# Spectral filter on one core: half of the mode sum moved from TensorE to VectorE

## What was changed

VectorE waits for a group's roots and adds the second half of them (two modes) to the first (two modes), in place; TensorE then sums two products for a group where it summed four, 8 for a batch instead of 16. VectorE copies the spectrum of group 1 behind the split instead of between the additions. Since group 1's spectrum then stays longer in its PSUM banks (2 and 3), the bins' sums go to bank 0 and the filler products behind them to bank 1.

```diff
-        e_bands = ps[:, 2, 0:NBINS]
+        e_bands = ps[:, 0, 0:NBINS]
...
                 pe.wait_ge(z_copied, b.at(2 * GROUPS, 2))
                 for g in range(GROUPS):
-                    pe.wait_ge(rooted, b.at(GROUPS, g + 1))
-                    for m in range(MG):
+                    pe.wait_ge(paired, b.at(GROUPS, g + 1))
+                    for m in range(MG // 2):
                         mm = nc.tensor.matmul(mag_sums, matrix["ident"], roots[g][:, HW_ * m:HW_ * m + HW_],
-                                              start=(g == 0 and m == 0), stop=(g == GROUPS - 1 and m == MG - 1),
+                                              start=(g == 0 and m == 0), stop=(g == GROUPS - 1 and m == MG // 2 - 1),
                                               skip_group_check=True)
                     mm.then_inc(modes_summed, 1)
...
-                keep_warm(3, 3)
+                keep_warm(3, 1)
...
-                for g in range(GROUPS):
+                def add_pairs(g):
+                    dve.wait_ge(rooted, b.at(GROUPS, g + 1))
+                    two = HW_ * MG // 2
+                    nc.vector.tensor_tensor(roots[g][:, 0:two], roots[g][:, 0:two], roots[g][:, two:2 * two],
+                                            ALU.add).then_inc(paired, 1)
+
+                add_squares(0)
+                copy_spectrum(0)
+                for g in range(1, GROUPS):
                     add_squares(g)
-                    if g < GROUPS - 2:
-                        copy_spectrum(g)
+                    add_pairs(g - 1)
+                add_pairs(GROUPS - 1)
...
-                for g in range(GROUPS - 2, GROUPS):
+                for g in range(1, GROUPS):
                     copy_spectrum(g)
```

More of the change, by code:

```diff
@@ L290, in spectral_filter @@
         rooted = sem("rooted")
+        paired = sem("pairs_of_modes_summed")
         modes_summed = sem("modes_summed")
```

## What the kernel has to compute

```python
x_proj = jnp.einsum('mc,bchw->bmhw', w_in, x)                  # 256 channels to 16 modes
fs = jnp.fft.fftshift(jnp.fft.fft2(x_proj, norm='ortho'), axes=(-2, -1))
mag = jnp.abs(fs)
mag_avg = mag.mean(axis=1)                                     # over the 16 modes
weighted = (mag_avg * high_mask).reshape(B, -1)
energy = jax.vmap(lambda w: jax.ops.segment_sum(w, bin_idx, num_segments=N_BINS))(weighted)
...  # smooth, take up to two peaks among the 180 angles
gain = ...  # 1.2 near a peak's angle, 0.8 elsewhere at high frequency, 1 at low
fs_enh = fs * gain[:, None, :, :]
x_enh = jnp.fft.ifft2(jnp.fft.ifftshift(fs_enh, axes=(-2, -1)), norm='ortho').real
out = jnp.einsum('cm,bmhw->bchw', w_out, x_enh)
return x + out
```

## Where the time went without the edit

| | before |
|---|---|
| time, median of 3 runs | 1424.78 us (1420.77 to 1427.46) |
| profiled execution, its own time | 1423.55 us |
| its span | 1421.7 us |
| TensorE products (PE) busy | 1190.7 us, 84% |
| VectorE (DVE) busy | 906.8 us, 64% |
| ScalarE (ACT) busy | 316.4 us, 22% |
| DMA queue q1, share of 16 engines | 97.4% |
| HBM traffic | 379 GB/s over the span |
| chain that ended last | PE 41%, DMA 35%, DVE 19%, SPq 2%, issue 2%, ACT 1% |

### Its profile

The page is one execution under the profiler, slowest core; times in us unless marked ns, Lnnn a source line. Parts: engine busy times, 40 slices in busy tenths (PEclk is TensorE's granted clock), DMA queues, the critical chain, the costliest instruction groups (busy, mean ns, idle before and its releaser), DMA issues.

```text
span 1421.7 us, 32316 instructions
## 1 busy us (share of the span) xinstructions
PE 1190.7 (84%) x14132; PEld 806.0 (57%) x14132; DVE 906.8 (64%) x1461; ACT 316.4 (22%) x833; POOL 0.2 (0%) x4
## 2 busy tenths in 40 slices
PE   7988878878798897888878788887988878888865
PEld 3565646656465564655646565564655546556454
DVE  0475775757747577575656757677466775757667
ACT  2221213222131221322212122221312213122110
POOL 0000000000000000000000000000000000000000
PEclk9999999999999999999999999999999999999998
DMA  9969999999999999999999999999999999999949
GB/s 360 376 248 401 403 390 391 365 391 387 407 395 381 395 370 415 384 393 396 378 394 402 384 393 372 392 381 412 387 359 401 375 417 387 385 398 383 417 173 379
DMA packets 144858, 540.93 MB, mean 380 GB/s; under 512 B 13008, under 2 KB 13392, under 8 KB 144592
## 3 DMA queue, kind: packets, MB, share of 16 engines
q1 hardware_dynamic: 144720, 538.87, 97.4%
HBM read 270.39 MB, written 268.44 MB: 379 GB/s over the span
## 4 chain that ended last, share of the span: by engine, by line
PE 41%; DMA 35%; DVE 19%; SPq 2%; issue 2%; ACT 1%; DVEq 0%
DMA x_slots<-in_x 21%; DMA out<-x_slots 13%; PE ps L482 11%; DVE x_slots L720 9%; PE ps L421 6%; PE ps L583 4%; PE ps L534 4%; PE ps L543 4%; PE ps L554 4%; PE ps L463 3%; PE ps L439 2%; SPq L348 2%; DVE spectrum L828 1%; PE ps L566 1%; PE ps L445 1%
## 5 line engine op out<-in xcount | busy, mean ns | idle before, releaser
L720 DVE TENSOR_TENSOR x_slots<-ps,x_slots 128x1024 f32<-128x1024 f32 x512 | 604.0, 1219 | 204.2 <-PE ps L482 204.2
L482 PE MATMUL ps<-room,w_out_sb 32*128 32x256 f32 x4096 | 298.9, 405 | 100.5 <-DVE x_slots L720 99.8
L421 PE MATMUL ps<-x_slots,w_in_sb 128*32 128x256 f32 x4096 | 277.8, 387 | 67.1 <-DMA x_slots<-in_x 65.7
L482 PEld LDWEIGHTS ps<-room,w_out_sb 32*128 32x128 f32 x4096 | 195.9, 187 | 189.3 <-issue 183.1
L421 PEld LDWEIGHTS ps<-x_slots,w_in_sb 128*32 128x32 f32 x4096 | 106.0, 109 | 169.4 <-DMA x_slots<-in_x 100.3
L612 ACT COPY projected<-ps 128x256 f32<-128x256 f32 x256 | 95.4, 373 | 449.2 <-PE ps L421 449.2
L445 PE MATMUL ps<-mats_sb 128*128 128x256 bf16 x1028 | 153.1, 275 | 4.3 <-DMA mats_sb<-in_mats 4.3
L463 PE MATMUL ps<-mats_sb,spectrum 128*128 128x128 f32 x1024 | 146.1, 286 | 4.6 <-DVE spectrum L828 4.6
L463 PEld LDWEIGHTS ps<-mats_sb,spectrum 128*128 128x128 f32 x1024 | 126.5, 194 | 32.3 <-issue 23.2
L439 PE MATMUL ps<-mats_sb,projected 128*128 128x128 f32 x512 | 111.7, 300 | 21.5 <-ACT projected L612 18.9
L445 PEld LDWEIGHTS ps<-mats_sb 128*128 128x128 bf16 x1028 | 90.8, 99 | 58.5 <-issue 42.8
(11 more groups left out here) (53 smaller groups left out, 562.2 us busy)
## 6 DMA issues: line engine op xcount, KB each, us to landing
out<-x_slots SPq DMA_DIRECT2D x512, 512.0 KB, 11.4
x_slots<-in_x SPq DMA_DIRECT2D x240, 1024.0 KB, 13.4
x_slots<-in_x SPq DMA_DIRECT2D x32, 512.0 KB, 12.4
bin_counts_sb<-in_bin_counts SPq DMA_DIRECT2D x1, 1150.5 KB, 18.0
mats_sb<-in_mats SPq DMA_DIRECT2D x1, 482.0 KB, 3.6
w_out_sb<-in_w_out_t SPq DMA_DIRECT2D x8, 16.0 KB, 11.2
theta_sb<-in_theta SPq DMA_DIRECT2D x1, 65.0 KB, 10.6
reach_sb<-in_reach SPq DMA_DIRECT2D x1, 65.0 KB, 11.4
```

Source lines behind the costliest of these rows:

```text
L421: mm = nc.tensor.matmul(pj[BAND * j:BAND * j + BAND, :], w_in_sb[:, k, :], xs[:, b.slot(t), k, 2 * W * rows:2 * W * rows + 2 * W], start=( ...
L482: mm = nc.tensor.matmul(expanded[n % 3][:, bank, columns], w_out_sb[rows, e, P * k:P * k + P], y_sb[block % 4][rows, :], start=True, stop= ...
L720: nc.vector.tensor_tensor(rows, expanded[n % 3], rows, ALU.add).then_inc(added, 1)
```

## A guess before measuring

The prediction took TensorE's product records as ending last in the spectrum stage, with DMA limiting what arrives: 0.9 us a batch, 14.5 us for 16, of which 10.5 us reach the end, giving 1414 us, range 1407 to 1423.

## Measured

Run time went down by 0.84%.

The changed kernel took 1411.75 us in the median of 7 runs (1408.51 to 1416.62), beside 1424.58 us (1420.77 to 1427.46, 7 runs) for the kernel before in the same runs. The ratio is 0.9916, with a 95% interval of 0.9893 to 0.9939: faster by 0.84%. The profiled execution took 1410.35 us with a span of 1408.6 us, 13.1 us less than before.

What follows compares the result with a forecast made beforehand.

Steps and rivals of the forecast that it cites:

- The stage gets 0.9 us shorter: Spectrum stage, last root to split: with half the products the split starts near 406.9 instead of 407.81, 14.5 us for 16.
- VectorE's addition of two modes to two costs 0.30 us: Spectrum stage, between last root and TensorE's last four records: VectorE's addition of 130 f32 elements takes about 0.30 us.
- The later copies of group 1's spectrum cost nothing: Behind the split: four copies of 1.43 us become six of 2.15, ending at 410.94, ahead of the next step at 411.25.
- DMA takes back a quarter to a third: Stores and loads behind the stage: only two thirds to three quarters of the 14.5 us, 10.5 us, reach the end.
- the stretch that the forecast named as room: At 424 to 428 us DMA has too little to do (328 GB/s, share 0.91), so earlier additions and stores fill a gap.
- The rival, 1428 us: DMA traffic takes back all the gain and six copies overrun the energy chain by some 0.2 us a batch; no separate chance.

## Afterwards

### Why the prediction was right, and what it sized wrongly

The main cause: TensorE was the last to end in the sum of the 16 modes' roots, and this sum lies on the chain that every batch waits for. Behind it come VectorE's split of the sum into bf16 parts, TensorE's products of the bins and their spread to all partitions. Times are counted from the last fold, VectorE's work on a batch's last tile ahead of the transform. The kernel before passed 32 product records there (two for each of 16 products), 0.115 us apart, as soon as TensorE was done with the transform (404.09 in the batch shown), and ended at 407.77, 1.9 us behind the end of the last root at 405.87. In the changed kernel only four of 16 records have to wait for the last root and its addition, and VectorE's idle time ahead of the split went from 2.39 to 0.75 us. With the number of products alone put back to 16, and VectorE's additions and new order kept, the kernel took 1426.49 us beside 1424.35, and the gain was gone.

- **The stage gets 0.9 us shorter.** Right: the split of the sum starts 10.96 us behind the last fold of a batch instead of 11.82, 0.86 us earlier, 13.8 us for 16 batches. The forecast had the last root in its place (9.46 us behind the fold in both), 1.01 us from its end to the split; the trace has 1.08 (403.02 to 404.10). For 16 batches it counted 14.5 us, 0.7 too many.
- **VectorE's addition of two modes to two costs 0.30 us.** Right: 0.29 to 0.30 us. The Trainium skill ("VectorE: DVE Perf Modes", "The TRN2 errata — SBUF-src ops pay a fixed extra latency per instruction") gives (N + 151)/0.96 ns for an f32 addition, an estimate of 293 ns for 130 elements and of 428 for 260; the page checks the formula at 512 and 2048 elements. The trace agrees: 0.29 to 0.30 us, and 0.42 to 0.43 for the addition of squares of 260.
- **The later copies of group 1's spectrum cost nothing.** Right, and they bring nothing either. The six copies take 2.10 us behind the split, and VectorE still idles 0.37 us for the spread afterwards. The new order alone, with 16 products, took 1423.51 us beside 1424.35. The changed kernel with the copies back in their old place took 1410.47 us, and the split was only 0.09 us later. The move frees a place in which VectorE had room.
- **DMA takes back a quarter to a third.** The forecast let two thirds to three quarters of the stage's gain reach the end, as DMA would take the rest. This term is the one that looks mis-sized. I forecast 10.5 us of 14.5; 12.8 us arrived by the medians and 12.0 (8.7 to 15.2) by the ratio, of 13.8 us that the stage gave up. The interval holds 10.5 as well, so this change alone does not show the term wrong; and the two errors, a stage sized 0.7 us too long and a share sized too small, would pull in opposite ways, which helps the total. Three other kernels ask the same. With the copies in their old place the chain gave up 12.3 us and the time fell by 12.4. With two steps of VectorE cut from the split of the kernel before it was 8.3 and 6.8 us. With steps added to the changed kernel's split, until its chain was 0.71 us longer a batch than that of the kernel before, and TensorE kept at work with filler products, it was 11.4 and 8.5 us. Over the four together 39.7 of 45.8 us arrived, 87%. I had read the DMA share of 1.03 with 418 GB/s as a full pipe behind the stage, and counted only the windows under that as room. But the share was 1.00 in both kernels over 15 batches while the rate rose from 386 to 390 GB/s. In the batches shown, the stretch that the forecast named as room (28 to 32 us behind the last fold) went from 328 to 373 GB/s and from a share of 0.91 to 0.97, as it said. The stretch right behind the fold has 322 GB/s at a share of 1.06 before and 310 at 0.98 in the changed kernel: it is slow in both, and not closed. Which stretches gave the rest is not shown. Whether DMA takes nothing or up to a third stays open, since each interval is wider than that difference. That DMA's throughput alone bounds the kernel is ruled out: cutting 0.52 us of VectorE's work a batch, with TensorE's products and DMA's traffic as before, made it 0.48% faster.
- **The rival, 1428 us: the six copies overrun the next step by 0.2 us a batch, and DMA takes back the rest of the gain.** It did not come about: VectorE idles 0.37 us behind the six copies, and 12.0 us arrived.

The windows right behind the fold, of the kernel before and of the changed one, and the changed one's stretch 28 to 32 us behind it (length, PE, PEld, DVE, ACT, POOL, granted clock, DMA share, GB/s):

```profile
396.00:400.00 4.00, 3.65 (x62) 3.36 (x61) 0.68 (x2) 1.52 (x3) 0.00 (x0) 1.00 1.06 322
```
```profile
393.00:397.00 4.00, 3.65 (x61) 3.35 (x61) 0.69 (x2) 1.37 (x3) 0.00 (x0) 1.00 0.98 310
...
421.00:425.00 4.00, 3.09 (x40) 2.17 (x35) 2.92 (x3) 0.37 (x1) 0.00 (x0) 1.00 0.97 373
```

### What to carry to other kernels

Where several engines work in a row on groups, look at what is still queued when the last input arrives, not at who is busiest: TensorE had 1.9 us of small products left behind the last root, and four additions of 0.3 us on VectorE, of which only the last stands behind the last root, bought 0.86 us of them. If such a stage lies once in every period of the chain, a DMA share close to 1 is no reason to write its gain off: here about 87% of what four kernels gave up or added arrived, with wide intervals. Check it by shortening or lengthening the chain at another engine. When a test adds a wait, look at TensorE's granted clock before you read the time.

### What the runs showed of the hardware that I had not expected

- Behind a gap of 2.10 us TensorE's granted clock fell, mostly to 0.50, in 11 of 16 batches of the profiled execution, and stayed at 1.00 in the other five. It cost about 13 us (1446.13 us without and 1431.78 us with fillers, 0.89% by the ratios). Fourteen more filler products, which left a gap of 0.57 us, kept it at 1.00 in all 16. The kernel before, with a gap of 0.54 us there behind six fillers, had 1.00 as well.
- A busy share of DMA of 1.00 to 1.06 went with anything from 322 to 424 GB/s, so the share alone did not tell whether more could pass.
- VectorE's operations of 0.28 to 0.42 us with their inputs ready started 0.2 to 0.34 us apart; the sum of their durations overstates such a stretch. Two copies (0.75 us) put between the additions cost 0.09 us where the sum of durations had given 0.5.
